# Windowed attention with a post-norm FFN: half of P transposed by VectorE and moved by DMA

## What was changed

For heads 0 to 7 the exps no longer write to `pr` but to `pq`, laid out [four 32-key blocks g][32 keys i][16 head halves k], so that the elements of one head lie 32 bytes apart. One VectorE instruction transposes all 32x32 squares of `pq` in place (2048 elements in each of 128 partitions). Sixteen DMAs, each of 32 partitions by 1 KB, move the squares between partition groups into `pqT`. `attend` takes heads 8 to 15 first, from `pT` as before, then heads 0 to 7 from `pqT`, as a stationary side with a stride of 16 elements. The groups ("PT", w, 0) and ("PT", w, 1) on TensorE and their copies are gone. ScalarE evicts projection groups 2 and 3 between exps 0 and exps 1. `ms` has seven slots in place of eight; `pr` and `pT` have two buffers in place of three and four. The folding of the FFN weight starts earlier, in other places of periods 1 and 2, and its loads are issued behind the moves of the squares.

```diff
-NP = 3
-NT = 4
-NM = 8
+NM = 7
...
-    pr = S("pr", [128, NP, D], BF16)
-    pT = S("pT", [128, NT, NCH, W], BF16)
+    pq = S("pq", [128, 4, 32, 16], BF16)
+    pqT = S("pqT", [128, 4, 32, 16], BF16)
+
+    pr = S("pr", [128, 2, D], BF16)
+    pT = S("pT", [128, 2, NCH, W], BF16)
...
-        return {(1, 5): [0], (1, 6): [1], (2, 1): [2, 3], (2, 2): [4], (2, 3): [5, 6],
-                (2, 4): [7]}.get((s, place), [])
+        return {(1, 1): [0, 1], (1, 3): [2, 3], (1, 5): [4], (1, 6): [5], (2, 1): [6],
+                (2, 2): [7]}.get((s, place), [])
...
+            def move_squares(w):
+
+                e.wait_ge(s_tr, w + 1)
+                if w >= 1:
+                    e.wait_ge(s_av, 2 * w)
+                for a in range(4):
+                    for g in range(4):
+                        e.dma_start(out=pqT[32 * g:32 * g + 32, a], in_=pq[32 * a:32 * a + 32, g]
+                                    ).then_inc(s_pt, 16)
...
-                if s == 0:
-                    load_wf(0)
-                    load_wf(1)
-                if s == 1:
-                    load_wf(2)
-                    load_wf(3)
-                    load_wf(4)
+                if s < NW:
+                    move_squares(s)
+                if s < 2:
+                    for c in range(4 * s, 4 * s + 4):
+                        load_wf(c)
...
-                for b in range(2):
+                squares = pqT[:].rearrange("p a t k -> p (a t) k")
+                for b in (1, 0):
+                    if b == 0:
+                        e.wait_ge(s_pt, 256 * (w + 1))
                     for j in range(2 * b, 2 * b + 2):
...
+                            for kc in range(1 if first(w) else 0, 2):
+                                t = e.matmul(o, pT[:, j - 2, 2 * hh + kc, :] if b == 1
+                                             else squares[:, :, 2 * h + kc],
+                                             v_sb[:, (w - 1 + kc) % 8, h * 64:h * 64 + 64],
+                                             start=(kc == 0 or first(w)), stop=(kc == 1))
                     t.then_inc(s_av, 1)
...
                     scores(s, 2)
                     scores(s, 3)
-                    transpose_p(s, 0)
-                    transpose_p(s, 1)
                 if 2 <= s <= NW + 1:
...
+                if w >= 1 and j == 0:
+
+                    e.wait_ge(s_pt, 256 * w)
+                elif w >= 1 and j >= 2:
+                    e.wait_ge(s_dense, number["PT", w - 1, j] + 1)
...
+                    if j < 2:
+                        to = pq[:, :, :, 2 * h + lo // W:2 * h + 2].rearrange("p g i k -> p k g i")
+                        p = ms[:, i % NM, lo:2 * W].rearrange("p (k g i) -> p k g i", g=4, i=32)
+                    else:
+                        to = pr[:, j - 2, 256 * hh + lo:256 * hh + 256]
+                        p = ms[:, i % NM, lo:2 * W]
+                    e.activation(to, p,
                                  AF.Exp, bias=mneg[:, w % 2, h:h + 1], scale=-1.0,
...
                 if s < NW:
                     exps(s, 0)
+                evict(s, 2, 4)
                 if s < NW:
                     exps(s, 1)
-                evict(s, 2, 4)
-                if s < NW:
-                    evict_p(s, 0)
...
+            def transpose_squares(w):
+                e.wait_ge(s_e, H * w + 8)
+                p = pq[:].rearrange("p g i k -> p g k i")
+                e.transpose(out=p, in_=p).then_inc(s_tr, 1)
...
                 if s < NW:
                     mask_max(s, 2)
-                    evict_p(s, 1)
+                    transpose_squares(s)
                     mask_max(s, 3)
```

More of the change, by code:

```diff
@@ L139, in build_program @@
     s_e = sem("s_e")
+    s_tr = sem("s_tr")
+    s_pt = sem("s_pt")
     s_av = sem("s_av")
@@ L261, in build_program @@
         count_fold(s, 3)
-        if s < NW:
-            count(("PT", s, 0), "ACT")
-            count(("PT", s, 1), "DVE")
         if 2 <= s <= NW + 1:
@@ L315, in _ @@
                         [128, D])).then_inc(s_bo, 16)
[L316 to L319, removed]
                 for w in ffn_of(s - 1):
@@ L445, in attend @@
                     e.wait_ge(s_dd, nth["V", w // STW, 3, 1])
-                for b in range(2):
+                squares = pqT[:].rearrange("p a t k -> p (a t) k")
+                for b in (1, 0):
+                    if b == 0:
+                        e.wait_ge(s_pt, 256 * (w + 1))
                     for j in range(2 * b, 2 * b + 2):
-                        n = 4 * w + j
-                        g = ("PT", w, j)
-                        e.wait_ge(s_da if evicted_by[g] == "ACT" else s_dd, nth[g])
+                        if b == 1:
+                            g = ("PT", w, j)
+                            e.wait_ge(s_da if evicted_by[g] == "ACT" else s_dd, nth[g])
                         for hh in range(4):
@@ L469, in transpose_p @@
                         e.wait_ge(s_e, 4 * n + c // 2 + 1)
-                    t = e.transpose(bank[:, c * W:(c + 1) * W], pr[:, n % NP, c * W:(c + 1) * W],
+                    t = e.transpose(bank[:, c * W:(c + 1) * W], pr[:, j - 2, c * W:(c + 1) * W],
                                     ident[:])
@@ L482, in transpose_ao @@
                 bank = free_bank(("AT", w))[:].bitcast(BF16)
-                for half in range(2):
-                    e.wait_ge(s_ao, 2 * w + half + 1)
+                for half in (1, 0):
+                    e.wait_ge(s_ao, 2 * w + 2 - half)
                     for c in range(4 * half, 4 * half + 4):
@@ L591, in evict_p @@
                 if w >= 1:
-                    e.wait_ge(s_av, 2 * (w - 1) + j // 2 + 1)
-                e.copy(pT[:, j].rearrange("p c f -> p (c f)"), dn[number[g] % 4][:].bitcast(BF16)
+                    e.wait_ge(s_av, 2 * (w - 1) + 1)
+                e.copy(pT[:, j - 2].rearrange("p c f -> p (c f)"), dn[number[g] % 4][:].bitcast(BF16)
                        ).then_inc(s_da, 1)
@@ L638, in exps @@
             def exps(w, j):
-                n = 4 * w + j
                 lo = W if first(w) else 0
-                if n >= NP:
-                    e.wait_ge(s_dense, number["PT", (n - NP) // 4, (n - NP) % 4] + 1)
+                if w >= 1 and j == 0:
+                    e.wait_ge(s_pt, 256 * w)
+                elif w >= 1 and j >= 2:
+                    e.wait_ge(s_dense, number["PT", w - 1, j] + 1)
                 if j == 0 and w >= 2:
@@ L650, in exps @@
                     e.wait_ge(s_t, i + 1)
-                    e.activation(pr[:, n % NP, 256 * hh + lo:256 * hh + 256], ms[:, i % NM, lo:2 * W],
+                    if j < 2:
[5 more added lines that the diff above has]
+                    e.activation(to, p,
                                  AF.Exp, bias=mneg[:, w % 2, h:h + 1], scale=-1.0,
@@ L687, in _ @@
             e.wait_ge(s_const, 2)
-            e.wait_ge(s_zero, 1)
+            e.wait_ge(s_zero, 2)
             for s in range(NW + 2):
@@ L741, in evict_p @@
                 if w >= 1:
-                    e.wait_ge(s_av, 2 * (w - 1) + j // 2 + 1)
-                e.tensor_copy(out=pT[:, j].rearrange("p c f -> p (c f)"),
+                    e.wait_ge(s_av, 2 * (w - 1) + 1)
+                e.tensor_copy(out=pT[:, j - 2].rearrange("p c f -> p (c f)"),
                               in_=dn[number[g] % 4][:].bitcast(BF16)).then_inc(s_dd, 1)
@@ L797, in normalise @@
                 e.wait_ge(s_rec, w + 1)
-                for b in range(2):
-                    e.wait_ge(s_av, 2 * w + b + 1)
+                for b in (1, 0):
+                    e.wait_ge(s_av, 2 * w + 2 - b)
                     e.tensor_tensor(
@@ L833, in _ @@
                     e.memset(pr[:], 0.0).then_inc(s_zero, 1)
+                    e.memset(pq[:], 0.0).then_inc(s_zero, 1)
                     e.wait_ge(s_bias, 48)
```

## What the kernel has to compute

```python
def attention(x, Wq, bq, Wk, bk, Wv, bv, Wo, bo):
    q, k, v = split_heads(x @ Wq + bq), split_heads(x @ Wk + bk), split_heads(x @ Wv + bv)
    # windows of 128; keys and values of a window: the window before and the window itself
    dots = einsum('bwid,bwjd->bwij', q_w, k_w) * 64 ** -0.5
    attn = softmax(where(causal | pad, -max, dots))          # P: 128 x 256 for each head and window
    return merge_heads(einsum('bwij,bwjd->bwid', attn, v_w)) @ Wo + bo

def ffn(x, W, b, V_r, C):
    return x @ W.T + b + (x @ V_r) @ C.T

x = layernorm(x + attention(x, ...))
x = layernorm(x + ffn(x, ...))
```

## Where the time went without the edit

| | |
|---|---|
| Time, median of 3 runs | 1528.02 us (1527.37 to 1528.86) |
| The profiled execution: its time, and its span | 1529.62 us, 1528.1 us |
| Spans of the 8 cores | 1523.2 to 1528.1 us |
| Mean granted TensorE clock, of full speed | 0.982 to 0.985 |
| Busy: TensorE matmul, weight load | 1459.8 us (96%), 777.1 us (51%) |
| Busy: VectorE, ScalarE, GpSimd | 1057.3 us (69%), 1045.0 us (68%), 470.2 us (31%) |
| Exps on ScalarE (L651), 128x256 | 1024 of 498 ns |
| VectorE adding 128x512 f32 (L815) | 256 of 692 ns |
| DMA | 110.39 MB, mean 72 GB/s |

### Profiler output for the unedited kernel

One profiled execution on the slowest core, in us unless ns is written; L12 is line 12 of the kernel. 1 busy time (PEld: TensorE's weight loads), 2 busy tenths in 40 slices (PEclk: granted clock), 3 DMA queues, 4 the chain that ended last, 5 costly groups with the idle time before them and its releaser, 6 DMA issues.

```text
span 1528.1 us, 39014 instructions; the slowest of 8 cores (1523.2 to 1528.1 us)
## 1 busy us (share of the span) xinstructions
PE 1459.8 (96%) x11360; PEld 777.1 (51%) x11360; DVE 1057.3 (69%) x3362; ACT 1045.0 (68%) x2959; POOL 470.2 (31%) x339
## 2 busy tenths in 40 slices
PE   5999999999999999999999999999999999999675
PEld 2444555555555555555555555555555555555442
DVE  3376776776776677677667677767767776776773
ACT  3556767766866776776677677677667667767772
POOL 1331322332332332233233233223323323322332
PEclk9999999999999999999999999999999999999887
DMA  9971221221222122122122212212212221210111
GB/s 274 300 174 50 71 69 37 70 70 45 61 71 54 53 70 70 36 71 71 44 62 70 62 44 70 70 36 71 70 46 60 70 59 48 64 56 29 50 44 47
DMA packets 34092, 110.39 MB, mean 72 GB/s; under 512 B 3872, under 2 KB 3872, under 8 KB 33888
## 3 DMA queue, kind: packets, MB, share of 16 engines
q1 hardware_dynamic: 25488, 92.81, 18.4%
q0 software_dynamic: 8400, 15.09, 6.5%
HBM read 89.40 MB, written 33.55 MB: 80 GB/s over the span
## 4 chain that ended last, share of the span: by engine, by line
PE 89%; DMA 4%; issue 3%; DVE 2%; ACT 1%; DVEq 0%; POOLq 0%; POOL 0%; SPq 0%; ACTq 0%
PE dn L496 15%; PE dn L505 14%; PE dn L356 14%; PE dn L370 13%; PE dn L363 13%; PE dn L470 8%; PE sh L436 4%; PE dn L478 3%; PE dn L486 2%; PE sh L458 2%; PE sh L455 2%; ACT pr L651 1%; DMA wt<-Wk 1%; DMA wt<-Wq 1%; DMA wo<-Wq 1%
## 5 line engine op out<-in xcount | busy, mean ns | idle before, releaser
L651 ACT ACTIVATE pr<-ms,mneg 128x256 bf16<-128x256 f32 (+1 forms) x1024 | 505.0, 498 | 0.0
L787 DVE CUSTOM_DVE_ANT_0 ms<-sh,mask 128x256 f32<-128x256 f32 (+1 forms) x1024 | 361.9, 415 | 0.6 <-PE sh L428 0.6
L945 POOL TENSOR_SCALAR res<-res,rstd,nmr 128x1024 f32<-128x1024 f32 x64 | 76.5, 1195 | 724.3 <-ACT nmr L667 712.8
L815 DVE SCALAR_TENSOR_TENSOR res<-dn,res 128x512 f32<-128x512 f32 x256 | 176.7, 692 | 161.6 <-PE dn L496 141.3
L505 PE MATMUL dn<-wo,aoT 128*128 128x512 bf16 x1024 | 231.5, 379 | 1.5 <-ACT aoT L613 1.5
L356 PE MATMUL dn<-xT,wq 128*128 128x512 bf16 x960 | 228.1, 380 | 1.3 <-POOL xT L901 1.1
L363 PE MATMUL dn<-xT,wk 128*128 128x512 bf16 x960 | 226.8, 379 | 0.0
L496 PE MATMUL dn<-wt,x2T 128*128 128x512 bf16 x976 | 224.7, 384 | 1.8 <-DVE wt L773 1.8
L370 PE MATMUL dn<-wv,xT 128*128 128x512 bf16 x960 | 219.6, 379 | 0.0
L651 ACT ACTIVATION_READ_ACCUMULATOR pr<-ms,mneg 128x1 f32 x1024 | 196.9, 192 | 0.0
L661 ACT ACTIVATE lnv<-mv,eps_c 128x1 f32<-128x1 f32 x128 | 37.6, 294 | 227.0 <-DVE mv L824 223.4
(11 more groups left out here) (103 smaller groups left out, 1773.2 us busy)
## 6 DMA issues: line engine op xcount, KB each, us to landing
res<-x SPq DMA_DIRECT2D x64, 512.0 KB, 6.0
out<-res SPq DMA_DIRECT2D x64, 512.0 KB, 3.4
xT<-xt POOLq DMA_DIRECT2D x56, 256.0 KB, 5.4
wt<-Wo SPq DMA_DIRECT2D x8, 512.0 KB, 6.0
wt<-xt SPq DMA_DIRECT2D x7, 512.0 KB, 7.3
wt<-Wq SPq DMA_DIRECT2D x5, 512.0 KB, 7.8
wo<-Wk SPq DMA_DIRECT2D x4, 512.0 KB, 8.2
wt<-Wk SPq DMA_DIRECT2D x4, 512.0 KB, 8.7
```

What stands on the lines that cost most here:

```text
L651: e.activation(pr[:, n % NP, 256 * hh + lo:256 * hh + 256], ms[:, i % NM, lo:2 * W], AF.Exp, bias=mneg[:, w % 2, h:h + 1], scale=-1.0, acc ...
L787: e.tensor_tensor_reduce(out=ms[:, i % NM, lo:2 * W], in0=quad_banks(j)[hh % 2][:, at + lo:at + 2 * W], in1=mask[:, lo:2 * W], scale=-0.12 ...
L815: e.scalar_tensor_tensor(out=y[:, hs], in0=dn[number[g] % 4][:], scalar=1.0, in1=y[:, hs], op0=ALU.mult, op1=ALU.add).then_inc(s_dd, 1)
```

## A guess before measuring

TensorE was taken to bound the steady part, in 64 periods of 22.5 us. A gain of 75 us, less 19 (seven slots), 13 (weight loads) and 5 (start), left 38 us: 1490 us against 1528, range 1445 to 1545.

## Timing with the edit

Change in run time: +39.0%.

The changed kernel takes 2122.7 us (median of 4 runs, 2121.1 to 2126.3) against 1527.8 us: ratio 1.390, 95% interval 1.387 to 1.392. That is 595 us more. The profiled execution has a span of 2124.7 us; the cores lie between 2102.7 and 2124.7 us, at a mean granted clock of 0.897 to 0.905, where before they had 0.982 to 0.985. In some executions of any of these kernels the cores of one die ran at a lower clock and took longer; the times here are of the other executions.

The account below looks back on a forecast made before the run.

Parts of the forecast that it names:

- what leaves TensorE's queue comes off the time: TensorE, steady part: busy in 297.94 of 300 us, so work removed from its queue shortens the time, barring a new wait.
- the transpose is off the path at some 2.8 us: VectorE: transposing 2048 elements takes some 2.8 us, at the pace of 0.69 us for 512, and replaces a copy.
- ScalarE only loses a copy of 1 us: ScalarE, off the path: it loses a copy of 1 us; the main forecast charges nothing for strided exps.
- My own counter-scenario: Strided weight loads or exp writes cost several times more; at four times, about 1600 us; chance of slower overall 0.25.
- VectorE, 69% busy, has room: VectorE: the transpose replaces a copy on an engine 69% busy, so it stays off the path.
- Weight loads with a stride, charged 13 us: TensorE, attention: 16 loads take 0.72 us; at 1.3 times as long, 0.2 us more a period, 13 us.
- Seven slots of `ms`: The eighth masked maximum waits for the first exp, delaying key eviction, normalisation and `ao`: 0.3 us a period, 19 us.
- The start, charged 5 us: First windows: loads of the FFN weight come behind the first moves of the squares, costing 5 us.
- Sixteen issues in 6 us: DMA moves: sixteen issues at 0.38 us take 6 us, landing by 829, ahead of the next attention at about 833.
- The gain of 75 us: TensorE: 16 transposes fewer a period, 1.00 us, plus a gap of 0.18 us: 1.18 us x 64 = 75 us.

## Afterwards

### Why the prediction was wrong

I forecast 1490 us, faster, with 0.25 for slower; the kernel takes 2122.7 us. The main cause is two writes with a stride of 32 bytes in SBUF, the transpose's above all. VectorE's transpose of `pq` takes 8.89 us a window, and the exps of heads 0 to 7 on ScalarE take 1.5 us each where they took 0.50. With the transpose alone made contiguous the kernel took 1705 us, with the exps alone made contiguous 1854 us, and with both 1521 us, so that the two together are 602 us against a loss of 595.

- **That what leaves TensorE's queue comes off the time, unless a new wait takes its place: right, and the new wait came.** TensorE stood up to 4.7 us a period in front of the second half of the output projection, for a bank whose eviction VectorE had queued behind the transpose. Those waits sum to 257 us between 200 and 2000 us. The idle stretches also cost clock: eight matmuls behind such a wait took 3.57 us in place of 1.89, and the mean granted clock fell from 0.98 to 0.90. An estimate from TensorE's busy time, 24.3 us a period against 21.7 in the kernel with both writes contiguous, puts 170 us of the loss down to it.
- **That the transpose is off the path at some 2.8 us: the step that failed first, and the costliest.** It took 8.89 us and was on the path. I took the pace of an addition of 512 contiguous elements (0.69 us) for a transpose of 2048 that writes 32 bytes apart. The contiguous transpose fits: it took 2.31 us, and with contiguous exps too the kernel took 1521 us. Laid out as in the change it takes 3.8 times as long. A kernel whose transpose read contiguous rows and wrote with the stride (its exps contiguous) took 8.88 us for it and 1857 us in all, as much as with the stride on both sides (8.94 us and 1854 us), so the strided write is enough for the whole cost. No run only read with the stride, and none tried another stride. The Trainium skill, "SBUF — State Buffer", section "Door 1: The DMA port swizzle", says that SBUF has lines of 16 bytes and that consecutive accesses must hit a line at least twice to run at full pace. At 32 bytes each element has a line of its own, and the traces agree in direction: 3.8 times for the transpose. The rule speaks of any access; that the stride of the read added nothing beside that of the write is shown by the two runs alone.
- **That ScalarE only loses a copy of 1 us: the second step that failed.** The copy went, but each of the eight exps to `pq` lasts 1.0 us longer, and the next one starts 1.1 us after it in place of 0.5; the read of its accumulator rose from 0.19 to 0.48 us. In one period the eight took 10 us with one projection eviction among them, so the transpose started later, and so did the eviction of `x2T` that the FFN waits for (83 us of waits between 200 and 2000 us). With the transpose contiguous, these exps alone kept the kernel at 1705 us. My own counter-scenario named the strided write of the exps, but worked out its 1600 us from the weight loads alone; the transpose's own stride was not among them. It stood plainly in the diff, as the inner step of the view that the transpose writes.
- **That VectorE, 69% busy, has room: right on average, and of no use.** What counts is the place in its queue: the evictions that free TensorE's banks stand behind the transpose, and TensorE has not 8.9 us of other work until then. In the kernel with both writes contiguous VectorE was 81% busy (323 of 400 us) and TensorE still bounded.
- **Weight loads with a stride, charged 13 us: right in kind, short in size.** With contiguous loads an otherwise equal kernel took 17 us less, 0.27 us a period.
- **Seven slots of `ms`, the ring between masked maximum and exp, charged 19 us for a later `ao` (the attention's normalised output): not settled.** Without the transpose and with contiguous exps, TensorE was busy in 399.7 of 400 us, so the delay was not seen in the period. With contiguous weight loads as well it was busy in 397.85, and the scores behind the attention took 0.84 us in place of 0.54 in the window looked at, as if waiting for `ao`. No run had eight slots.
- **The start, charged 5 us for loads of the FFN weight behind the first moves: short.** In the kernel without the transpose and with contiguous exps the fourth normalisation came 16 us later than before (177.3 against 161.3 us). A fold waits for such a load, 8.5 us on TensorE; 12.5 us more come from what the prediction left out, that window 1's exps can't write the single buffer `pq` until window 0's moves have landed; the first of those loads came in at about the same time.
- **Sixteen issues in 6 us: short by 4.** They take 10.0 us, 0.63 us each; the 0.38 us was the issue of one larger DMA. That mattered far less than the transpose: with four larger DMAs, issued in 2.4 us, the changed kernel still took 2054 us.
- **The gain of 75 us (1.18 us a period) from the matmuls that leave TensorE: somewhat overstated.** With the VectorE transpose left out and exps and weight loads contiguous, the period went from 22.47 to 21.56 us, 0.9 us or some 58 us over 64 periods, and the time to 1493.8 us, 34 us below before. Of the 41 us that are missing, some 17 are in the period and some 15 in the late start. That 1493.8 us is close to the forecast 1490 us means nothing: this kernel leaves out the transpose and its strides.

What stays open: whether a transpose placed behind the evictions in VectorE's queue, or a second buffer for `pq` with it, would hide the 8.9 us. Neither was tried. A second buffer alone would hardly do: taking 7.7 us out of the loop of the single buffer gave 1.0 us a period. The shares of the two writes are not additive (418 and 269 us against 602), as each lengthens stretches that the other already holds up.

### What to carry to other kernels

When a layout is chosen so that one side of a transfer stays cheap, look at who has to write it: here a stride of 32 bytes kept the DMA rows at 1 KB, and for each such write two engines took three to four times as long. Price an instruction by a row of the same engine with the same access pattern, and where the trace has none, treat its length as unknown rather than as the contiguous one. An engine with 30% idle time may still have no room for one long instruction, if the evictions that free the bounding engine's banks stand behind it in the same queue.

### What the runs showed of the hardware that was not expected

- A VectorE transpose of 128x2048 bf16 (2048 elements in each of 128 partitions) took 2.31 us with contiguous writes and 8.88 us with writes 32 bytes apart, whether it read contiguously (8.88 us) or with the same stride (8.94 us).
- ScalarE's exp over 128x256 took 0.50 us with a contiguous bf16 result and 1.5 us with a result 32 bytes apart, and such exps followed each other 1.1 us apart in place of 0.5; the read of the accumulator after each took 0.48 us in place of 0.19.
- TensorE's weight load of 128x128 with a stride of 32 bytes had a mean of 166 ns against 98 ns. Sixteen such loads a period made the attention's 32 matmuls 0.54 us longer, the smallest price of the three strides.
- DMAs of 32 KB were issued 0.63 us apart from SyncE, and landed 1.9 us after issue (median).
